# Another order of all steps, and 619 fillers in place of 731, in a two-block transformer kernel

## What was changed

Only the table `ORDER` differs. The ranks of all steps are replaced by those of another search, which took TensorE's clock as full, and the fillers were set into idle places of the order found; there are 619. Ranks are now counted in ones instead of twenties. No function, plan, tile or ring changes. The core of the diff:

```diff
 ORDER = {
-    "a_load": (0, 180, 160, 3120, 3100, 7360, 10240, 13500, 16700, 19500, 22940, 25580, 28980, 31980, 36580, 39280),
-    "w_fill": (20, 40, 60, 80, 100, 120, 220, 240, 280, 300, 320, 340, 360, 380, 520, 540, 560, 580, 600, 620, 720,
...
-    "p_plan": (33520, 47440, 55600, 57920),
...
-    "q_pad0": (53101,),
-    "q_pad1": (53102,),
...
+    "a_load": (0, 8, 9, 57, 155, 325, 475, 624, 768, 935, 1093, 1219, 1410, 1668, 1728, 1854),
+    "w_fill": (1, 2, 3, 4, 5, 6, 11, 13, 14, 15, 16, 17, 18, 26, 27, 31, 32, 33, 34, 35, 41, 42, 45, 46, 48, 49, 50,
...
+    "d_mx0": (277, 395, 529, 673, 830, 979, 1136, 1303, 1463, 1671, 1829, 1993, 2090, 2290, 2451, 2574),
+    "d_max0": (278, 399, 531, 676, 831, 984, 1137, 1304, 1464, 1674, 1841, 2000, 2113, 2300, 2452, 2580),
...
+    "f_scatter": (573, 815, 905, 1164, 1189, 1499, 1501, 1632, 1830, 2166, 2293, 2295, 2474, 2670, 2674, 2787),
+    "p_plan": (1618, 2269, 2678, 2779),
...
+    "q_pad7": (2584,),
+    "q_pad6": (2587,),
...
 }
```

More of the change, by code:

```diff
@@ L124 @@
 ORDER = {
-    "a_load": (0, 180, 160, 3120, 3100, 7360, 10240, 13500, 16700, 19500, 22940, 25580, 28980, 31980, 36580, 39280),
-    "w_fill": (20, 40, 60, 80, 100, 120, 220, 240, 280, 300, 320, 340, 360, 380, 520, 540, 560, 580, 600, 620, 720,
[46 rows of a table removed]
-    "a_xT": (140, 400, 1240, 3820, 4480, 9780, 10940, 15000, 17880, 20960, 23780, 27940, 31160, 34980, 37460, 40780),
-    "a_xTc": (200, 480, 1320, 3900, 4560, 9920, 12600, 15500, 18280, 21340, 24320, 27960, 31360, 35160, 37500, 40860),
-    "a_qkv": (260, 640, 2040, 4200, 6960, 10700, 13800, 16920, 19820, 23200, 26300, 29840, 33400, 37060, 40300, 42580),
@@ L176 @@
[L176 to L186, removed]
-    "b_sc0": (940, 1860, 4500, 7860, 11020, 14200, 16440, 19280, 22580, 26560, 30160, 33380, 37540, 39460, 42620,
-        45880),
@@ L189 @@
-    "b_tanh0": (960, 1920, 4660, 8000, 11120, 14280, 16620, 19560, 22660, 26620, 30280, 33480, 37600, 39600, 42680,
-        46340),
-    "b_sc1": (1000, 1880, 4520, 8380, 11620, 14820, 16600, 19320, 22680, 26780, 30480, 33660, 37720, 39820, 42660,
-        45920),
-    "b_tanh1": (1040, 2120, 4700, 8480, 11660, 14860, 16680, 19880, 22920, 26800, 30560, 33740, 37860, 39920, 42700,
-        46380),
-    "b_sc2": (1100, 2320, 5120, 8620, 11980, 14980, 16800, 21300, 23220, 27240, 31000, 33680, 38020, 39940, 42880,
-        47920),
@@ L197 @@
-    "b_tanh2": (1120, 2800, 5140, 8700, 12120, 15060, 17120, 21360, 23240, 27340, 31080, 33760, 38100, 40080, 43120,
-        48000),
-    "b_exp0": (1140, 2140, 4680, 8060, 11680, 14840, 17080, 19860, 22860, 27320, 30540, 33720, 37760, 39840, 43140,
-        46460),
-    "b_sc3": (1180, 2460, 5280, 9380, 12440, 15540, 17980, 21460, 24660, 27580, 31480, 33880, 38040, 40280, 43220,
-        48240),
-    "b_sc4": (1200, 3260, 5360, 9600, 12540, 15800, 18060, 21560, 24940, 28520, 31820, 34200, 38140, 40580, 43260,
-        48680),
@@ L205 @@
-    "b_mask0": (1280, 2840, 5520, 8240, 12320, 15160, 17500, 20220, 24100, 28240, 30580, 34160, 38400, 40140, 43660,
-        47580),
-    "b_exp1": (1300, 2160, 5460, 9220, 12140, 15080, 17100, 20880, 24340, 27900, 31060, 34400, 38080, 40100, 43720,
-        47980),
-    "b_mask1": (1340, 2860, 5560, 9340, 12380, 15880, 17520, 21040, 24760, 28260, 31600, 34640, 38420, 40340, 44100,
-        48580),
-    "b_tanh3": (1360, 3300, 5400, 9460, 12560, 15560, 18100, 21540, 24800, 27600, 31860, 34020, 38180, 40420, 43240,
-        48560),
@@ L213 @@
-    "b_exp2": (1380, 3320, 5480, 9240, 12360, 15480, 18120, 21700, 24360, 28000, 31120, 34800, 38220, 40400, 43760,
-        48040),
-    "b_sc5": (1480, 3540, 5600, 9760, 12900, 16100, 18240, 21980, 25080, 28960, 32180, 34300, 38760, 41860, 45600,
-        49320),
-    "b_tanh4": (1500, 3340, 5440, 9860, 12580, 16200, 18140, 21580, 25140, 28560, 31940, 34320, 38200, 40600, 43300,
-        48740),
-    "b_tanh5": (1520, 3740, 5680, 9940, 13260, 16340, 18260, 22020, 25360, 29120, 32260, 34360, 38800, 41960, 45700,
-        49380),
@@ L221 @@
-    "b_exp3": (1540, 3360, 5500, 9540, 12620, 15760, 18460, 21720, 25200, 28020, 31880, 34820, 38540, 41520, 44140,
-        48720),
-    "b_exp4": (1560, 3720, 5660, 9900, 13020, 16320, 18560, 22180, 25900, 29100, 32280, 35140, 38720, 42000, 45220,
-        49140),
-    "b_exp5": (1580, 3880, 6060, 9960, 13300, 16660, 18620, 22200, 25920, 29240, 32480, 35200, 38840, 42020, 45720,
-        49560),
-    "b_mask2": (1600, 3380, 5840, 9520, 12660, 15900, 18500, 22040, 24820, 29040, 32000, 35060, 38500, 40500, 44120,
-        49220),
@@ L229 @@
-    "b_mask3": (1620, 3700, 5860, 9820, 12940, 16160, 18580, 22460, 25980, 29060, 32220, 35940, 38980, 41580, 44780,
-        49280),
-    "b_mask4": (1640, 3920, 6020, 10020, 13400, 16820, 18600, 22540, 26160, 29180, 32900, 35960, 39140, 42100, 45320,
-        49680),
-    "c_pv0": (1780, 3840, 6180, 9740, 12860, 16260, 18880, 22320, 24880, 29160, 32200, 35860, 38920, 40980, 44640,
-        49660),
-    "c_pv1": (1900, 3960, 6380, 10160, 12880, 16300, 18940, 22400, 25060, 29300, 32380, 36060, 39120, 42300, 44660,
-        49740),
@@ L237 @@
-    "b_mask5": (1940, 4020, 6240, 10280, 13440, 16880, 18640, 22640, 26200, 29440, 33040, 36160, 39180, 42120, 45780,
-        49760),
-    "c_pv2": (2060, 4060, 6400, 10540, 13660, 16960, 19060, 22700, 26380, 29700, 33160, 36240, 39200, 42340, 46160,
-        49800),
-    "c_pv3": (2080, 4140, 6600, 10580, 13720, 17160, 19100, 22840, 26400, 29780, 33560, 36260, 39240, 42360, 46200,
-        50200),
-    "c_sum": (2180, 4240, 6640, 11140, 13780, 17300, 19160, 23060, 26740, 29980, 33700, 36280, 39440, 42520, 46680,
-        50480),
@@ L245 @@
-    "c_ob": (2600, 4340, 6780, 11600, 14100, 17760, 19420, 23280, 26940, 30340, 33840, 36400, 39540, 42860, 46840,
-        50640),
-    "c_o": (2640, 4540, 6840, 12100, 14320, 17940, 19440, 23960, 27220, 30960, 34380, 36860, 39660, 43400, 47000,
-        50800),
-    "c_oT": (2780, 4980, 6940, 12200, 14340, 18340, 19800, 24120, 27740, 31240, 35120, 37400, 39780, 43520, 47280,
-        50840),
-    "c_oTc": (2820, 5380, 6980, 12300, 14540, 18520, 20160, 24300, 27920, 31500, 35220, 37440, 39900, 43700, 47320,
-        51120),
@@ L253 @@
-    "a_pow": (2880, 5540, 7460, 11280, 14300, 17540, 20520, 24080, 27160, 31620, 34180, 37700, 40920, 43560),
-    "c_y": (3020, 5420, 7020, 12520, 14740, 18780, 20720, 24600, 28480, 31520, 35380, 37800, 39980, 43900, 47380,
-        51340),
-    "c_r": (3040, 5640, 7500, 12640, 15420, 18820, 21060, 24680, 28580, 31580, 35600, 37940, 40040, 44180, 47720,
-        51540),
-    "c_mo": (3060, 5720, 7560, 12760, 15860, 19000, 21120, 24740, 28720, 31680, 36120, 37960, 40240, 44480, 48080,
-        51600),
@@ L260 @@
-    "c_pow": (3080, 5820, 7880, 12780, 16140, 19200, 21140, 25000, 29080, 32240, 36200, 38380, 40520, 44760, 48620,
-        51680),
-    "c_xh": (3280, 6000, 8260, 13200, 16280, 19300, 21520, 25120, 29220, 32300, 36220, 39360, 41280, 45080, 48760,
-        51760),
-    "d_xT": (3680, 6160, 8360, 13240, 16480, 19400, 22160, 25520, 29320, 32420, 36420, 39580, 41660, 45180, 49080,
-        51940),
-    "d_xTc": (3760, 6200, 8460, 13280, 16640, 19540, 22220, 25540, 29360, 32460, 36660, 39760, 41780, 45200, 49160,
-        52020),
@@ L268 @@
-    "d_qkv0": (3860, 6620, 9160, 13380, 16760, 19700, 22720, 26000, 29480, 32840, 36800, 39800, 42160, 45460, 49620,
-        52100),
-    "d_qkv1": (3980, 6860, 9440, 13560, 16780, 19780, 22740, 26100, 29500, 32920, 36840, 40160, 42320, 45560, 49640,
-        52420),
-    "d_b0": (4000, 6700, 9320, 13520, 16900, 19760, 22820, 26060, 29520, 33000, 36900, 40000, 42240, 45500, 49940,
-        52260),
-    "d_b1": (4080, 7080, 9560, 13640, 16980, 19840, 22900, 26120, 29560, 33080, 36920, 40220, 42400, 45760, 49960,
-        52480),
@@ L276 @@
-    "d_hi": (4120, 7100, 9580, 13700, 17000, 19900, 22980, 26140, 29580, 33280, 36940, 40380, 42560, 45840, 50000,
-        52500),
-    "d_lo": (4160, 7380, 9800, 13740, 17020, 19940, 23000, 26180, 29600, 33340, 36960, 40540, 42740, 46020, 50060,
-        52520),
-    "p_bT": (4460,),
-    "d_stack": (4580, 7400, 9840, 13840, 17060, 20240, 23180, 26240, 29960, 33800, 37140, 40820, 42960, 46120, 50100,
-        52540),
-    "c_x1": (4600, 6040, 10560, 12920, 18540, 19740, 23160, 26320, 30220, 34140, 36740, 40120, 42460, 47500, 51660,
-        54500),
@@ L285 @@
-    "p_bTc": (4640,),
-    "d_qT": (5300, 7540, 10200, 14220, 17380, 20620, 23360, 26660, 30000, 33820, 37880, 41040, 43040, 46440, 50220,
-        52840),
-    "d_kT": (5340, 7920, 10320, 14240, 17480, 20660, 23440, 26700, 30040, 33940, 38000, 41160, 43080, 46640, 50460,
-        53080),
-    "p_parts": (5580,),
-    "d_kTc": (5620, 7940, 10420, 14600, 17620, 20780, 23600, 26840, 30240, 34340, 38160, 41320, 43360, 46920, 50580,
-        53120),
-    "d_qTc": (5700, 7960, 10380, 14420, 17420, 20760, 23580, 26820, 30260, 33960, 37980, 41260, 43200, 46500, 50540,
-        53020),
@@ L295 @@
```

(224 more changed lines are left out.)

30 lines of the change are left out of this document (added), and 143 rows, old and new, of the table ORDER.

## The program it belongs to

```
x = layernorm(x + attn1(x))   # x: 16 x 256 x 128
x = layernorm(x + ffn(x))
# attn1: q, k, v = x @ w; rms_norm and rope on q and k; 16 heads of 8, 4 kv heads
#        scores = tanh(q k^T / sqrt(8) / 50) * 50, causal, softmax, @ v, @ w_o
# ffn:   hn = layernorm(x) * g + b; full attention with biases, 16 heads of 8 (softmax)
#        x = x + (o @ wo + bo); hn2 = layernorm(x) * g + b
#        idx = argmax(hn2 @ gate_w + gate_b)          # one of 8 experts for each token
#        y = relu(hn2 @ w1[e] + b1[e]) @ w2[e] + b2[e]; out = x + y[idx]
```

## The kernel as it stood

| | before |
|---|---|
| median of three runs | 651.87 us (651.38 to 655.87) |
| profiled execution | 655.88 us, span 654.1 us |
| mean granted clock of TensorE | 0.941 of full |
| busy share | PE 88%, DVE 75%, ACT 64%, POOL 64% |
| fillers | 731 |

### Profiler output for the unedited kernel

One profiled execution on the slowest core, in us unless ns is written; L12 is line 12 of the kernel. 1 busy time (PEld: TensorE's weight loads), 2 busy tenths in 40 slices (PEclk: granted clock), 3 DMA queues, 4 the chain that ended last, 5 costly groups with the idle time before them and its releaser, 6 DMA issues.

```text
span 654.1 us, 17034 instructions
## 1 busy us (share of the span) xinstructions
PE 577.6 (88%) x6112; PEld 357.5 (55%) x6112; DVE 489.7 (75%) x1360; ACT 421.4 (64%) x645; POOL 416.7 (64%) x441
## 2 busy tenths in 40 slices
...
GB/s 134 158 11 8 2 67 2 10 2 10 38 7 18 10 25 4 28 1 11 35 10 100 51 91 22 11 1 8 52 42 93 97 24 339 61 144 147 165 150 14
DMA packets 31732, 35.98 MB, mean 55 GB/s; under 512 B 6891, under 2 KB 23697, under 8 KB 31649
## 3 DMA queue, kind: packets, MB, share of 16 engines
...
q0 software_dynamic: 2784, 6.43, 2.7%
...
...
## 4 chain that ended last, share of the span: by engine, by line
PE 52%; DVE 16%; issue 10%; POOL 7%; ACT 5%; SPq 4%; DMA 3%; another core or an unknown queue 1%; ACTq 0%; POOLq 0%; DVEq 0%
PE out L1033 8%; DVE mx L1386 7%; PE ring_p L857 6%; PE ring_s L1019 5%; PE ring_s L999 4%; PE ring_p L1099 4%; PE out L918 3%; PE ring_p L1087 3%; PE ring_s L905 3%; PE ring_p L970 2%; SPq L788 2%; DMA qs<-mT 2%; ACT p L1129 2%; PE ring_p L977 2%; PE out L942 2%
## 5 line engine op out<-in xcount | busy, mean ns | idle before, releaser
L1386 DVE TENSOR_REDUCE mx<-ring_s 128x4 f32<-128x1024 f32 x128 | 152.1, 1218 | 20.3 <-PE ring_s L999 17.3
L1160 ACT ACTIVATE p<-ring_s 128x1024 f32<-128x1024 f32 x128 | 125.0, 1030 | 30.9 <-PE ring_s L1019 27.4
L857 PE MATMUL ring_p<-blank 128*128 128x256 f16 x633 | 111.9, 286 | 17.0 <-DMA w_qkv<-in_L_attn_w_v 9.5
L1129 ACT ACTIVATE p<-ring_s 128x1024 f32<-128x1024 f32 x96 | 96.5, 1023 | 42.6 <-PE ring_s L905 38.8
L1590 POOL TENSOR_SCALAR stack<-stack 128x256 f16<-128x256 f16 (+1 forms) x96 | 65.5, 704 | 65.9 <-DVE stack L1378 33.7
L1606 POOL TENSOR_SCALAR_AFFINE_SELECT p<-p 128x512 f32<-128x512 f32 (+1 forms) x96 | 76.0, 801 | 47.2 <-ACT p L1133 46.7
L1587 POOL TENSOR_TENSOR rs<-ms,small 128x40 f32<-128x40 f32 x14 | 96.0, 6858 | 15.3 <-DVE ms L1249 14.9
L1133 ACT ACTIVATE p<-p 128x1024 f32<-128x1024 f32 x96 | 99.1, 1060 | 0.5
L857 PEld LDWEIGHTS ring_p<-blank 128*128 128x128 f16 x633 | 58.0, 102 | 53.0 <-issue 25.1
L1033 PE MATMUL out<-p,v 128*32 128x256 f32 x1024 | 71.1, 407 | 0.0
L999 PE MATMUL ring_s<-kc,qs 32*128 32x256 f16 x512 | 51.8, 284 | 12.2 <-DVE mx L1386 4.4
(11 more groups left out here) (169 smaller groups left out, 1086.5 us busy)
## 6 DMA issues: line engine op xcount, KB each, us to landing
...
qs<-mT SPq DMA_DIRECT2D x64, 2.0 KB
...
out<-t_y,t_idx POOLq DMA_INDIRECT x39
...
```

The costliest lines, as they stand in the source:

```text
L857: nc.tensor.matmul(spare[:, 0:256], blank[:, 0:P], blank[:, 0:256], start=True, stop=True)
L1129: nc.scalar.activation(p1[:, u], bank(f"b_sc{u}", n)[:], ACT.Tanh, scale=float(ISQ / CAP)).then_inc(b_s.sem, 1)
L1160: nc.scalar.activation(p2[:, u], bank(f"e_sc{u}", n)[:], ACT.Exp, scale=float(ISQ)).then_inc(e_s.sem, 1)
L1386: nc.vector.tensor_reduce(mx2[:, t, 2 * pair:2 * pair + 2, 2 * k:2 * k + 2], bank(f"d_mx{j}", n)[:].rearrange("p (z g s) -> p z g s", z=2, ...
```

## On the chip

New time over old: 1.0945, so slower.

| | before | after |
|---|---|---|
| median | 650.37 us (646.75 to 655.87, 10 runs) | 711.98 us (710.11 to 714.54, 10 runs) |
| ratio after to before | | 1.0945, 95% interval 1.0906 to 1.0983 |
| profiled execution's span | 654.1 us | 710.0 us |
| mean granted clock | 0.941 | 0.883 |
| busy share | PE 88%, DVE 75%, ACT 64%, POOL 64% | PE 84%, DVE 68%, ACT 60%, POOL 59% |

The kernel became 61.6 us slower. The table of the new order is shorter, so every line number after it is 127 lower: L1587 of before is L1460 now.

A forecast was written before the change was run, and what follows sets the result against it. The prediction held the kernel bound by the order in which four engines hand buffers to each other. From 651.9 us it took 6 for fillers and 5 for waits, added 3 for the clock: about 644 us, range 627 to 658 us.

The forecast's parts named there:

- the sum: Whole kernel: 651.9 us less 6 for fillers, less 5 for waits, plus 3 for the clock, about 644 us.
- shorten hand-overs: Buffers passed between four engines: the new order should shorten these waits, 5 us for all together, a guess.
- The 46 us that it gave as the largest hand-over: VectorE's maximum, with 7% of the chain, named as the largest of the hand-overs the new order should shorten.
- 6 us were to leave with 112 fillers: TensorE's fillers at line 857, 39 us of the chain: removing 112 of 731 takes 6 us off in proportion.
- The clock was to fall by a point: Granted clock: fewer fillers lower it one point of 0.94, about 1% of TensorE's 340 us on the chain, 3 us.
- the strongest way to the slower side: Clock at 0.90, too few fillers in new idle places: TensorE's 340 us grow 15 us, kernel near 656 us.
- A poorer order: Added to the 0.90 clock case: with a poorer order too, the kernel would end near 660 us.

## Review

### Why the prediction was wrong: a 6.8 us step of GpSimd that the sum did not have

The main cause: the new order leaves too little other work between GpSimd's 6.8 us power and the steps that need it done. The power takes the root in the first attention for 14 of the 16 batches. Its reader on VectorE, and GpSimd's own masks, stacks and small powers, come due while it runs, and TensorE and ScalarE stand behind them (TensorE's idle time grew from 76.5 to 116.1 us; ScalarE's waits for the score products of the two attentions, on the pages of the two kernels, from 38.8 and 27.4 to 53.3 and 43.4 us). With this power cut from 40 columns to 1 the new order took 642.5 us in place of 712.0, a fall of 69.5 us; the same cut in the old order was worth 7.0 us (650.7 to 643.7 us). The difference, 62.5 us, accounts for the measured loss of 61.6 us; it holds the part of the loss that goes by way of the lower clock.

How the cost is shared: with the root released after 0.6 us, but GpSimd kept occupied by a power of the same size that nobody reads, the new order took 693.0 us. So 19.0 us went with VectorE's wait for the root, and the other 50.5 us with GpSimd's occupation. This is a share by the order of removal, as the two overlap: they hang on the same 6.8 us. The second share is put somewhat high, as the two powers together took 7.2 us (0.58 + 6.61) in place of 6.8. In the old order moving VectorE's reader right behind the power in nine batches sufficed by itself for 723.2 us. VectorE's wait of 38.1 us for the root is therefore not the whole cost: with the reader moved later in the new order the wait fell to 6.8 us and the kernel still took 697.6 us, as other waits behind the same power rose: TensorE's for masks from 11.9 to 18.5 us and for stacks from 7.5 to 12.4 us, VectorE's for the small power of the first normalisation from 10.0 to 17.3 us.

Point by point:

- The new order was to shorten hand-overs, by a guessed 5 us for all waits together. This step failed, in sign and size. It looked at VectorE's row maxima, took it for granted that a searched order waits less, and had no term for GpSimd, which held 7% of the chain. The 46 us that it gave as the largest hand-over were the maxima's own time on the chain; as a wait, the page of the kernel before lists 4.4 us for them, ahead of the matmuls of line 999. TensorE's idle time grew by 39.6 us. With the power cut to 1 column in both, the orders took 642.5 and 643.7 us, so even without the power's cost no gain from the new order shows.
- Of 39 us of fillers on the chain, 6 us were to leave with 112 fillers. No run shows a gain from this: with the power cut to 1 column 619 and 731 fillers end within 1.2 us of each other, in different orders. The sum counted all fillers on the chain in proportion. That a filler takes time only where something else was ready to run would explain it, but is not shown, as no run took fillers out of an unchanged order.
- The clock was to fall by a point and cost 3 us; the strongest way to the slower side was a clock of 0.90 and 656 us, 660 us with a poorer order. The clock fell to 0.883, but mostly as an effect: with the power cut to 1 column it stood at 0.937 with the same 619 fillers. Setting 436 more fillers in front of TensorE's waits brought it to 0.947 and won 12.6 us; the kernel still took 699.4 us. So the way to the other side was named by its symptom. A poorer order was in that sentence, but priced at 4 us.
- What could have been read beforehand: the page of the kernel before lists the power with 14 times 6858 ns and 96.0 us in all, longer than any other instruction of its list, and VectorE waited for it only 1.5 us. In the two tables the steps from the power to its reader shrink in batch 10 from 35, with seven VectorE steps among them, to 7 with none (ranks 27160 and 27860 in steps of 20, then 1307 and 1314). The ranks alone do not decide: in the new order the reader of batch 5 stands 6 steps behind its power and did not wait (the power ended at 154.4 us, the reader began at 157.9 us), and in the old order the reader of batch 11 stood 4 steps behind and did not wait either (330.4 and 335.0 us). A long step whose neighbours just fit in the old order is what a new order has to be held against first.

That GpSimd's later work stands behind the power is seen in the timeline of the new order: a power ran from 307.5 to 314.3 us, and the two masks behind it, whose inputs ScalarE made from 311.2 to 313.2 us, began only at its end, at 314.2 us. The Trainium skill, page "PSUM — Partial Sum Buffer", section "Engine vs sequencer instructions", says that the queues of ScalarE, VectorE and GpSimd are strict FIFO; the trace agrees, with the 4.87 us for which VectorE stood in front of the root's reader although it had other steps behind it.

What stays open: which of GpSimd's followers (masks, stacks, small powers) costs most. Each was seen to wait behind the power, none was moved alone.
